# Casting two expert tables DRAM to DRAM by GpSimd's DMAs instead of through SBUF

## The diff under test

The ring loads, the POOL casts and the stores of the table chunks are taken out. GpSimd issues instead 256 DMAs that read 128 half rows of float32 in DRAM and write them as bfloat16 to `tabb`, in the same order of chunks, with eight semaphores, so at most eight are in flight. The first eight are issued behind the last eight casts of the projection weights on POOL. The gathers still wait for all 256. SyncE has no part in the tables any more and goes from the loads of x to what follows.

```diff
--- before.py
+++ after.py
@@ -27,6 +27,7 @@
 NU = NB * KC
 RING = 4
 NCH = 2 * NEXP // 128
+NTAB = 8
 NSLOT = 11
 NG = 32
 NW0 = 28
@@ -142,7 +143,6 @@
     ring = [f32(A_RING + s * 4096, 1024) for s in range(RING)]
     xin = ring + [f32(A_MIX + 8192 + i * 4096, 1024) for i in range(4)]
     x_at = (0, 1, 2, 3, 4, 5, 6, 7, 0, 1, 2, 3, 6, 7, 0, 1)
-    tout = [b16(A_TOUT + s * 2048, 1024) for s in range(RING)]
     wk_m = [b16(A_WK + m * 2048, 1024) for m in range(KC)]
     wv_m = [b16(A_WV + m * 2048, 1024) for m in range(KC)]
     wr_m = [b16(A_WR + m * 2048, 1024) for m in range(KC)]
@@ -210,8 +210,7 @@
 
     ld_vec, ld_keys = sem("ld_vec"), sem("ld_keys")
     ld_x = [sem("ld_x%d" % i) for i in range(8)]
-    ld_ring = [sem("ld_ring%d" % i) for i in range(RING)]
-    st_tab = [sem("st_tab%d" % i) for i in range(RING)]
+    st_tab = [sem("st_tab%d" % i) for i in range(NTAB)]
     ld_pre = [sem("ld_pre%d" % i) for i in range(8)]
     ld_gu = [sem("ld_gu%d" % i) for i in range(2)]
     st_h1 = [sem("st_h1_%d" % i) for i in range(4)]
@@ -224,7 +223,7 @@
     ld_xt = [sem("ld_xt%d" % i) for i in range(4)]
     st_out = [sem("st_out%d" % i) for i in range(4)]
 
-    pool_iota, pool_pre, pool_cast, pool_d = (sem("pool_" + n) for n in ("iota", "pre", "cast", "d"))
+    pool_iota, pool_pre, pool_d = (sem("pool_" + n) for n in ("iota", "pre", "d"))
 
     pe_tr, pe_k, pe_v, pe_r, pe_q, pe_sim, pe_g, pe_u, pe_up, pe_h1, pe_wd, pe_wo = (
         sem("pe_" + n) for n in ("tr", "k", "v", "r", "q", "sim", "g", "u", "up", "h1", "wd", "wo"))
@@ -320,27 +319,15 @@
         def load_x(t):
             e.dma_start(out=xin[x_at[t]], in_=d_x[ts(t), :]).then_inc(ld_x[x_at[t]], 16)
 
-        def load_tab(n):
-            s = (n + 2) % RING
-            e.dma_start(out=ring[s], in_=(d_down, d_up)[n % 2][ts(n // 2), :]).then_inc(ld_ring[s], 16)
-
         for t in range(8):
             load_x(t)
 
-        for t, load, n in ((0, load_x, 8), (1, load_x, 9), (2, load_x, 10), (3, load_x, 11), (6, load_x, 12),
-                           (7, load_x, 13), (8, load_x, 14), (9, load_x, 15), (10, load_tab, 0), (11, load_tab, 1),
-                           (14, load_tab, 2), (15, load_tab, 3)):
+        for t, n in ((0, 8), (1, 9), (2, 10), (3, 11), (6, 12), (7, 13), (8, 14), (9, 15)):
             e.wait_ge(dv_xnt, t + 1)
-            load(n)
+            load_x(n)
         def load_xt(t):
             e.dma_start(out=xt[t % 4], in_=d_x[ts(t), :]).then_inc(ld_xt[t % 4], 16)
 
-        for n in range(NCH):
-            s = n % RING
-            e.wait_ge(pool_cast, n + 1)
-            e.dma_start(out=d_tabb[ts(n // 2), ts(n % 2, 1024)], in_=tout[s]).then_inc(st_tab[s], 16)
-            if n + RING < NCH:
-                load_tab(n + RING)
         e.wait_ge(pe_k, NU)
         load_xt(0)
         load_xt(1)
@@ -434,19 +421,24 @@
                allow_small_or_imprecise_dtypes=True).then_inc(pool_iota, 1)
         for half in (0, 64):
             e.dma_start(out=keys_t[half:half + 64, :], in_=d_keys).then_inc(ld_keys, 16)
+
+
+        def cast_tab(n):
+            s = n % NTAB
+            if n >= NTAB:
+                e.wait_ge(st_tab[s], 16 * (n // NTAB))
+            e.dma_start(out=d_tabb[ts(n // 2), ts(n % 2, 1024)], in_=(d_down, d_up)[n % 2][ts(n // 2), :]).then_inc(st_tab[s], 16)
+
         for c in range(NW0):
             d, w, m = pre_order[c]
             e.wait_ge(ld_pre[c % 8], 16 * (c // 8 + 1))
             e.tensor_copy(out=w[m], in_=pre_st[c % 8]).then_inc(pool_pre, 1)
-        for n in range(NCH):
-            s = n % RING
-            e.wait_ge(ld_ring[(n + 2) % RING], 16 * (n // RING + 1))
-            if n >= RING:
-                e.wait_ge(st_tab[s], 16 * (n // RING))
-            e.tensor_copy(out=tout[s], in_=ring[(n + 2) % RING]).then_inc(pool_cast, 1)
-        for s in range(RING):
-            e.wait_ge(st_tab[s], 16 * (NCH // RING))
-        e.wait_ge(pool_cast, NCH)
+            if c >= NW0 - NTAB:
+                cast_tab(c - (NW0 - NTAB))
+        for n in range(NTAB, NCH):
+            cast_tab(n)
+        for s in range(NTAB):
+            e.wait_ge(st_tab[s], 16 * (NCH // NTAB))
 
         def cast_d(c):
             if c < NIC:
```

## The computation

```
xn = layernorm(x)
s  = (sigmoid(xr @ Wr.T) * wkv(w, u, xk @ Wk.T, xv @ Wv.T)) @ Wo.T      # 1024 -> 1024
q  = xn @ Wq.T ; sim = q . keys ; indices, scores = product-key top-8    # 4 heads x 8 of 16384 experts
down = down_embed[indices] ; up = up_embed[indices]                      # rows of 1024, 32 per token
w  = silu(sum(xn * down)) * softmax(scores)
experts = sum(w * up)
mlp = (silu(xn @ Wg.T) * (xn @ Wu.T)) @ Wd.T                             # 1024 -> 4096 -> 1024
out = x + s * silu(mlp + experts)
```

## Baseline

| | |
|---|---|
| time, median of 3 runs | 1874.88 us (1871.47 to 1909.26) |
| the profiled execution, slowest core | span 1921.3 us (the other cores 1876.5 to 1913.0) |
| PE / DVE / ACT / POOL busy | 70% / 70% / 45% / 50% |
| DMA engines, mean busy share | 9 tenths or more in all 40 slices, 311 GB/s |
| HBM read, written | 504.91 MB, 91.23 MB |
| POOL casts of table chunks | 256, 1149 ns each |
| table stores | 256, 256 KB each, 9.4 us to landing |

### One profiled run, no edit

The page is one execution under the profiler, slowest core; times in us unless marked ns, Lnnn a source line. Parts: engine busy times, 40 slices in busy tenths (PEclk is TensorE's granted clock), DMA queues, the critical chain, the costliest instruction groups (busy, mean ns, idle before and its releaser), DMA issues.

```text
span 1921.3 us, 24716 instructions; the slowest of 8 cores (1876.5 to 1921.3 us)
## 1 busy us (share of the span) xinstructions
PE 1338.9 (70%) x5504; PEld 513.7 (27%) x5504; DVE 1347.2 (70%) x2827; ACT 861.6 (45%) x1666; POOL 952.2 (50%) x844
## 2 busy tenths in 40 slices
PE   1288978987899879981333666768566876667666
PEld 1133423433344334430000122223122322222222
DVE  5758787888778887881654766767566766667777
ACT  2545564555455554540322343434344444444444
POOL 2533343333333333344657765646556556655663
PEclk9889999999899989996555678879988998998898
DMA  9999999999999999999999999999999999999998
GB/s 291 308 312 315 309 311 319 306 303 302 291 314 304 307 303 308 304 305 281 321 328 322 305 328 316 318 307 318 313 318 323 311 315 325 319 316 314 325 321 284
DMA packets 202000, 597.54 MB, mean 311 GB/s; under 512 B 20864, under 2 KB 41344, under 8 KB 201856
## 3 DMA queue, kind: packets, MB, share of 16 engines
q0 software_dynamic: 73888, 268.73, 43.8%
q1 hardware_dynamic: 93456, 263.23, 43.2%
q10 hardware_dynamic: 34512, 63.99, 11.5%
HBM read 504.91 MB, written 91.23 MB: 310 GB/s over the span
## 4 chain that ended last, share of the span: by engine, by line
DMA 70%; POOL 8%; issue 8%; PE 7%; DVE 4%; ACT 2%; SPq 1%; ACTq 0%; DVEq 0%; POOLq 0%
DMA arena<-downE 31%; DMA arena<-tabb,expi 27%; DMA arena<-upE 5%; POOL arena L446 4%; POOL arena L478 3%; DMA arena<-wkS 3%; DMA arena<-wdT 2%; PE ps_a L643 1%; ACT arena L1179 1%; DVE arena L954 1%; PE ps_b L619 1%; SPq L341 1%; DMA arena<-wrS 1%; DVE arena L961 1%; PE ps_a L619 1%
## 5 line engine op out<-in xcount | busy, mean ns | idle before, releaser
L478 POOL DMA_INDIRECT arena<-tabb,expi x512 | 578.9, 1131 | 363.6 <-PE ps_a L643 114.1
L446 POOL CAST arena<-arena 128x1024 bf16<-128x1024 f32 x256 | 293.8, 1149 | 517.9 <-DMA arena<-downE 268.9
L954 DVE SCALAR_TENSOR_TENSOR arena<-arena 128x1024 bf16<-128x1024 bf16 x256 | 322.7, 1260 | 186.0 <-DMA arena<-tabb,expi 161.6
L1179 ACT ACTIVATE arena<-arena 128x1024 bf16<-128x1024 bf16 x256 | 270.5, 1057 | 336.1 <-DVE arena L961 271.6
L498 PE MATMUL ps_b<-arena 128*128 128x512 bf16 x1024 | 250.9, 388 | 41.2 <-ACT arena L1090 41.2
L643 PE MATMUL ps_a<-arena 128*128 128x512 bf16 x384 | 137.8, 448 | 183.9 <-DVE arena L915 165.3
L961 DVE TENSOR_TENSOR arena<-arena 128x1024 bf16<-128x1024 bf16 x256 | 178.2, 696 | 112.8 <-DMA arena<-tabb,expi 95.2
L498 PE MATMUL ps_c<-arena 128*128 128x512 bf16 x1024 | 245.6, 383 | 14.7 <-DVE arena L857 14.6
L1184 ACT ACTIVATE wfin<-dots 128x1 f32<-128x1 f32 x512 | 100.5, 203 | 253.0 <-DVE arena L954 195.2
L643 PE MATMUL ps_d<-arena 128*128 128x512 bf16 x320 | 119.4, 464 | 128.4 <-DVE arena L915 107.9
L915 DVE TENSOR_SCALAR arena<-c_identb,wfin,probs 128x128 bf16<-128x128 bf16 x512 | 177.0, 346 | 30.5 <-ACT wfin L1184 22.3
(11 more groups left out here) (102 smaller groups left out, 1619.7 us busy)
## 6 DMA issues: line engine op xcount, KB each, us to landing
arena<-downE SPq DMA_DIRECT2D x128, 512.0 KB, 10.9
arena<-upE SPq DMA_DIRECT2D x128, 512.0 KB, 11.3
tabb<-arena SPq DMA_DIRECT2D x256, 256.0 KB, 9.4
arena<-x_nat SPq DMA_DIRECT2D x32, 512.0 KB, 14.5
arena<-wgS ACTq DMA_DIRECT2D x32, 512.0 KB, 9.4
arena<-wuS ACTq DMA_DIRECT2D x32, 512.0 KB, 9.4
arena<-wdT SPq DMA_DIRECT2D x32, 512.0 KB, 10.8
arena<-h_scr SPq DMA_DIRECT2D x32, 352.0 KB
```

Of the source, the lines that this page charges most:

```text
L446: e.tensor_copy(out=tout[s], in_=ring[(n + 2) % RING]).then_inc(pool_cast, 1)
L478: e.indirect_dma_start(out=gslot[n % NSLOT], out_offset=None, in_=d_tabb, in_offset=IndirectOffsetOnAxis(ap=expi[:, n:n + 1], axis=0)).the ...
L954: e.scalar_tensor_tensor(out=gslot[slot][:, 0:1024], in0=gslot[slot][:, 0:1024], scalar=1.0, in1=xnl, op0=ALU.mult, op1=ALU.mult, accum_ou ...
L1179: e.activation(out=pdot[q % 2], in_=pdot[q % 2], func=AF.Copy, accum_out=dots[:, g:g + 1]).then_inc(ac_dots, 1)
```

## A guess before measuring

The prediction took the kernel as bound by DMA transfers where the change acts. Tables ending at 664 to 875 us instead of 900 would win 32 or 25 us; half taken off left about 15, 1874.9 to 1860 us, range 1815 to 2010.

## Timing with the edit

New time over old: 1.0224, so slower.

| | before | changed |
|---|---|---|
| time, median of 5 runs | 1884.21 us (1871.47 to 1909.26) | 1923.85 us (1914.32 to 1960.57) |
| ratio to before | 1 | 1.0224, 95% interval 1.0174 to 1.0275 |
| profiled execution, span of the slowest core | 1921.3 us | 1912.8 us |
| first ACT operation of the second stage, 8 cores, median | 891 us (885.7 to 915.4) | 933 us (925.7 to 939.3) |
| second stage from there, 8 cores, median | 990 us | 965 us |

What follows compares the result with a forecast made beforehand.

Steps and rivals of the forecast that it cites:

- a costly packet: Table stage: casting packet of about 390 ns instead of 310, tables ending near 1040 us, kernel at about 2015 us.
- the price of a casting packet, between 207 and 310 ns: Table DMAs: 4 KB read takes 207 ns if only the read counts, 310 ns if load and store both count.
- The prediction's own sum: Table stage: casting pairs take 424 to 635 us, the other 73 MB at 304 GB/s take 240 us.
- the 664 to 875 that were forecast: End of the tables: between 664 and 875 us, against 900 before the change.
- after that the matrix work at 868 us is the end of the stage: First stage: with tables at 664 us, matrix work ending at 868 us sets its end, 32 us won.
- 32 us to win: End of first stage: matrix work ends some 32 us before the last table store; all won if only reads count.
- nothing won or lost in the second stage: After the tables: gathers fill the DMA engines as before, at 320 GB/s or so, with no gain or loss.
- the strongest way to the slow side, a packet of 390 ns: Table stage: packets of about 390 ns, tables take 800 us, kernel about 2015 us; slower by over 2% had 0.35.
- The other way named, DVE quicker without POOL's casts: First stage: DVE runs faster without POOL casts, matrix work ends 20 us earlier as well, kernel about 1825 us.

## Afterwards

### Why the prediction was wrong

The prediction said 1860 us, 15 us faster, and gave 0.35 to a loss of over 2%. It came out 2.2% slower. The 1923.85 us lie inside the stated 1815 to 2010, but its upper part stood there for a costly packet, which is not what happened.

**The main cause.** The casting DMAs are not too expensive. Eight of them in flight make the transfers of ScalarE's queue late: the loads of the gate and up weights, with two buffers, land after 17.4 us (40.7 at worst) where they took 9.4 (14.4). ScalarE waits 98 us for them between 200 and 840 us (slowest core) and is held another 53 us by its own DMA issues, and PE and DVE wait for ScalarE. The last matmul of the projections starts at 924 us where it started at 877 (medians of eight cores), and the second stage, which needs them, starts 42 us later (891 and 933). Four runs of the changed kernel, with one thing altered in each (with four weight buffers, gathers five and six also wait for the last weight cast), bear this out. ScalarE's idle time behind its own DMAs is for 200 to 840 us, in us, medians of the cores:

| kernel | for weight loads | for stores of h1 | behind its DMA issues | last projection matmul starts |
|---|---|---|---|---|
| before | none | none | none | 877 |
| changed, eight table DMAs in flight | 92 | none | 52 | 924 |
| eight, four buffers for the weights | none | 54 | 57 | 893 |
| eight, weights in SyncE's queue (cores 0 to 3) | none | 76 | 7.5 | 865 |
| four in flight | 56 | none | 23 | 862 |
| two in flight | none | none | none | 811 |

Against the last row, each microsecond of such idle time goes with 0.6 to 0.8 us of delay. With four in flight and nothing else altered the kernel took 1890.6 us against 1923.85, though on a chip on which the kernel before is 1.7% slower; the ratio to the kernel before on the same chip is 0.9876 against 1.0224. That second chip never ran the changed kernel with eight.

**Two parts of the delay.** With the weight loads moved to SyncE's queue, the tables still eight deep, they landed in 14.1 us and never over 16.6 (the up weights: 18.5), and the ratio was 0.9899. So about 5 of the 8 us more in the median come from what the table DMAs keep in flight, and the long ones, up to 40 us, from sharing ScalarE's queue with the stores of h1, which are slowed in the same way (13.7 us before, 28.8 us now). A load in that queue had landed in 12.6 to 13.1 us (medians) in the first 175 us, when hardly a store had been issued. By the Trainium skill, DMA: Bandwidth & Descriptors, section "Queues, rings and completion order", a DMA engine goes round-robin between the queues it has work for and changes at packets. An equal turn alone would make a lone load's time independent of how many DMAs stand behind in the other queue; the runs show it grow with them (7.5, 11.7 and 17.4 us in the median with two, four and eight), so the measurement decides. Where in the engine the earlier ones are held no run shows.

**Step: the price of a casting packet, between 207 and 310 ns.** Right. It is 294 ns, against 317 for the load and store that it replaces, so both sides count nearly in full and the saving in engine time is only 7%. The prediction's own sum gives 842 us with 294 ns, and the tables ended at 842 us, inside the 664 to 875 that were forecast. By the Trainium skill, DMA: Bandwidth & Descriptors, section "SWDGE vs HWDGE vs iDMA", a cast in a DMA can only be issued by GpSimd. All 256 were issued there; no run tried another engine.

**Step: after that the matrix work at 868 us is the end of the stage.** This is the step that failed. It took 868 us as fixed and so put the cost of the change to every other transfer at nothing, without a reason, though ScalarE's loads share the DMA engines with the tables. The runs showed the last projection matmul 47 us later (877 to 924, medians of eight cores). The row to look at was the time to landing of those loads (9.4 us) with their two buffers, one load being needed about every 11 us. The change put a queue without any throttle but its depth beside them; before, the four ring buffers, POOL's cast and SyncE's store paced them. The step also read the slowest core alone. There the tables ended 31 us behind the matrix work; over the eight cores the first gather went out at 881 us in the median (870 to 901) and the last projection matmul started at 877. So there was far less than 32 us to win on most cores as long as the matrix work kept its pace.

**Step: nothing won or lost in the second stage.** Wrong by 25 us, in the kernel's favour: 965 us instead of 990. Six gathers have landed before the arithmetic is done. Six times 0.52 MB at 325 GB/s is 9.7 us, and the 17.12 us that the chain before spent on the first gather fall away; the sum, 27 us, is an estimate, and no run tried it alone. It fits that with four weight buffers, where four gathers go early, the second stage took 980 us, and 994 with four table DMAs in flight, where hardly any does. It does not fit that with two in flight, where the gathers start last of all, it took 982 us; so the cause stays open in part.

**Step: the strongest way to the slow side, a packet of 390 ns.** Wrong mechanism for the right side; that the range held the result is luck. The other way named, DVE quicker without POOL's casts, is real: the operation with the largest gain fell from 966 to 693 ns in the mean. With two casting DMAs in flight the last projection matmul started at 811 us in the median, but then the tables ended at 929 to 952.

**What bounds it.** Even repaired, the change is worth 1.2% (four in flight): the tables then land at 858 to 868 us with the DMA engines full. A faster first stage would need less time in the engines, and the cast saved only 23 ns in 317.

### What to carry to other kernels

Where DMAs of one queue are made deeper or lose the engine that paced them, look up the time to landing of every other queue's transfers and how many buffers they have: they got later here though no byte more was moved. Give a background copy the least depth that keeps the DMA engines full (here four of 256 KB; two were too few, eight too many), and do not put loads that an engine waits for into one queue with its stores. Count not only an engine's waits for data but also the time that its own DMA issues hold it. A cast from DRAM to DRAM cost nearly as much engine time here as the load and the store (294 and 317 ns), so it saves SBUF and an engine's work, but few DMA microseconds.

### What was not expected of the hardware

- A DMA from DRAM to DRAM, float32 to bfloat16, 4 KB read and 2 KB written, costs 294 ns of a DMA engine; a 4 KB load and a 2 KB store through SBUF cost 317 ns together (8 cores at work, engines full).
- Issuing a DMA can hold ScalarE's instruction stream: 6.26 us at 713.84 us in the changed kernel and up to 11.1 (a store of h1), up to 5.5 us with four in flight, never over 0.44 us with two (weight loads and stores of h1, the core read). With the weights in the queue of SyncE its issues took 0.5 us at most, but those of the h1 stores on ScalarE still up to 7.7 us (core 3).
- A casting DMA landed after 6.0 us with two in flight, 11.7 with four, 23.3 with eight. From the first issue to the first gather that is 3.4, 3.1 and 3.0 us per DMA, so beyond four more depth bought hardly any throughput, only time in the queue.
- DVE's operations on SBUF took longer only where a POOL cast ran beside them (up to 2148 ns for 1287, up to 1540 for 693); without the casts their means were 16% to 28% lower (916 to 747, 1525 to 1286, 966 to 693 ns).
